# Relative scores per query position in four column groups, and softmax rows six to a partition

## The chip, the cores and the metric

One NeuronCore of a Trainium2 chip runs the kernel. The metric is device time in microseconds (us), lower is better. The profile is one execution on the same core.

## The reference, cut to what matters

64 sequences of 81 tokens (49 image patches and 32 text tokens, width 256) pass a token embedding, an attention of 16 heads, a mixture of attention experts and a mixture of feed-forward experts. The change touches the third part only:

```python
gates = _topk_gates(x @ gate_w, 2)                        # 8 experts
q = (einsum('bsd,edh->bseh', x, q_w) + q_b) * HD ** -0.5  # HD = 128
k = x @ k_w + k_b;  v = x @ v_w + v_b
scores = einsum('bqeh,bkh->beqk', q, k)
rel_s  = einsum('bqeh,rh->beqr', q, rel_table)            # 129 relative positions
rel_idx = clip(pos[None, :] - pos[:, None], -64, 64) + 64
scores = scores + take_along_axis(rel_s, rel_idx[None, None], axis=-1)
p = softmax(scores)
ctx = einsum('beqk,bkh->bqeh', p, v)
out = einsum('bqeh,ehd,bqe->bqd', ctx, o_w, gates) + gates @ o_b
```

All of this is float32.

## The kernel before

The sequences go in 16 groups of four (GT = 4 x 81 = 324 tokens). The engines' programs are written by hand, each with its own order and its own semaphore waits; nothing reorders them. `loop` runs a first iteration, 14 equal ones and a last one. Iteration g does the attentions of group g and, spread between them, the feed-forward experts of group g - 1: `fill(n)` emits the next n of 32 units ("up" or "down" products of one expert, L550 to L552 and L564 to L567), so that TensorE has work while another engine finishes something. It also starts group g + 1 (`patches`, `embeddings`, `token_major`). The first iteration has no units; the last has no next group, and then does the feed-forward of its own group.

The stage that the change rewrites begins after the query projections of the eight experts (L725) and ends with the products of the softmax and the values (`ctx_product`, L763). It runs thus for each sequence b of the four:

- `s2_scores` (L741): the 648 rows (expert, query) of a sequence lie 108 to a partition tile, six tiles. Each tile is multiplied with `krel`, 81 keys beside 161 relative positions, 242 columns. Two tiles fill a PSUM bank.
- `s2_out` on ScalarE (L1021) and VectorE (L1403) copies keys' and relative scores to `sr`.
- `rel_store` (L423) writes the relative scores to DRAM (`rel_scratch`), and `rel_back` (L410) reads them back skewed, so that each query row gets the 81 positions it needs (`relb`): six transfers a sequence. All transfers but the output's are issued by SyncE (SP), in order.
- sum (L1440, or L1152 on GpSimd), maximum, subtraction, exponential, total and factor (L1408, L1413, L1422), then transposes (`p2_transposes`, L752) and `ctx_product`.

The gates of the attention experts are transposed (`gates1_transposed`, L782), go through DRAM (L430, L434), come back as 24 rows and are transposed once more (L802) to stand beside the softmax rows. The projection weights `moa_ow` are loaded (L418) into the room of the query weights, for `moa_output` (L771). `patches` (L479) of the next group lies between the scores and the first softmax transposes.

Of the kernel before, what the change touches and what calls it, by code (L numbers as in the profile page):

```python
# [21 lines left out]
ALU = mybir.AluOpType  # L22
# [22 lines left out]
KW = T + RW  # L45
# [6 lines left out]
FIRST_STEPS, BODY_STEPS = 2, 37  # L52
FILL_PROJ, FILL_LN = 2, 6
SR_FILLS = (0, 1, 1, 1)


PIECES = [(e, q, (e * T + q) // PT, (e * T + q) % PT, min(T - q, PT - (e * T + q) % PT))
          for e in range(EA // 2) for q in range(T) if q == 0 or (e * T + q) % PT == 0]
# [15 lines left out]
def build(nc, A, out):  # L74
    ctx = ExitStack()
    with ctx:
# [70 lines left out]
        krel = sb("krel", [128, NB, KW])  # L147
# [6 lines left out]
        sr_q8 = sb("sr", [128, NB, NP, KW])  # L154
        sr = sr_q8[0:PT]


        q8 = sr_q8[:].rearrange("p b e t -> p (b e t)")[:, 0:DC * HR * GT].rearrange("p (c b h) -> p c b h", c=DC, b=NB)

        normed1 = sr_q8[0:TT].rearrange("p b e t -> p (b e t)")[:, 0:NT * D].rearrange("p (n d) -> p n d", n=NT)  # L160
# [53 lines left out]
        rel_dram = nc.dram_tensor("rel_scratch", [NB, EA * T, RW], F32, kind="Internal")  # L214
# [23 lines left out]
        rel_out = [signal(f"rel_out{b}", 16) for b in range(NB)]  # L238
        relb_in = [signal(f"relb_in{b}", 16 * len(PIECES)) for b in range(NB)]
# [20 lines left out]
        gp_ps = signal("gp_ps")  # L260
        sr_ps = signal("sr_ps", 3 * NB)
# [24 lines left out]
        sr_act = signal("sr_act", 2 * NB)  # L286
# [26 lines left out]
        sr_dve = signal("sr_dve", 2 * NB)  # L313
# [12 lines left out]
        s2_add = signal("s2_add", NB - 1)  # L326
# [22 lines left out]
        def _(sp):  # L349
# [27 lines left out]
            def body(g, do_b, do_next):  # L377
# [26 lines left out]
                def rel_back(b):  # L404

                    sp.wait_ge(rel_out[b].sem, rel_out[b].at(g, 16))
                    for e, q, tile, row, rows in PIECES:
                        skewed = bass.AP(tensor=rel_dram, offset=(b * EA * T + e * T + q) * RW + T - 1 - q,
                                         ap=[[RW - 1, rows], [EA // 2 * T * RW, 2], [1, T]])
                        sp.dma_start(relb[row:row + rows, b, tile:tile + NP // 2 + 1:NP // 2, :],  # L410
                                     skewed).then_inc(relb_in[b].sem, 16)

# [4 lines left out]
                sp.wait_ge(qe_ps.sem, qe_ps.at(g, EA))  # L417
                sp.dma_start(turns[:, :], A["moa_ow"]).then_inc(moa_ow_in.sem, 16)  # L418
                def rel_store(b):

                    sp.wait_ge(sr_act.sem, sr_act.at(g, 2 * b + 2))
                    sp.wait_ge(sr_dve.sem, sr_dve.at(g, 2 * b + 2))
                    sp.dma_start(rel_dram.ap()[b].rearrange("(i p) r -> p i r", p=PT),  # L423
                                 sr[:, b, :, T:KW]).then_inc(rel_out[b].sem, 16)

                fill(SR_FILLS[0])
                rel_store(0)
                rel_store(1)
# [3 lines left out]
                rel_back(0)  # L432
                sp.wait_ge(gates_out.sem, gates_out.at(g, 16))
                sp.dma_start(gate_rows[:, :], bass.AP(tensor=gate_dram, offset=0,  # L434
                                                      ap=[[PT, NB * NP], [1, PT]])).then_inc(gates_in.sem, 16)
                fill(SR_FILLS[1])
                rel_store(2)
                rel_back(1)
                fill(SR_FILLS[2])
                rel_store(3)  # L440
                rel_back(2)
                fill(SR_FILLS[3])
                rel_back(3)
# [1138 lines left out]
```

## Time and profile before

| what | us |
|---|---|
| median of 3 runs (1962.97 to 1973.93) | 1970.33 |
| the profiled execution | 1973.15 |
| its span, first to last instruction | 1971.3 |
| TensorE busy | 1847.0 (94%) |
| VectorE, ScalarE, GpSimd busy | 1150.8, 783.4, 366.8 |
| mean granted TensorE clock | 0.977 |

TensorE is "PE" in the rows (its weight loads "PEld"), VectorE DVE, ScalarE ACT, GpSimd POOL. A float32 matmul appears as two records. Times within an iteration are read from the one whose query projections end at 924.81 us; iterations repeat every 117.13 us.

### The profile page before, as it was taken

The numbers are of one execution on the slowest core, as the hardware profiler recorded it, in microseconds if no ns is written. First come the engines' busy times: TensorE is split into PE (matmuls) and PEld (weight loads), VectorE is DVE, ScalarE is ACT, GpSimd is POOL, SyncE is SP. The second block draws the span as 40 slices with busy tenths as digits, with TensorE's granted clock in tenths as the row PEclk, the third lists the DMA queues.
The fourth block names the chain that finished last, engine by engine and source line by source line (L and its number), as shares of the span: only waits on it lengthen the run. The fifth ranks groups of instructions, "written<-read, shape, count | busy, mean of one in ns | idle before, by whom it ended". The sixth has DMA issues, their size and how long they took to land.

```text
span 1971.3 us, 40610 instructions
## 1 busy us (share of the span) xinstructions
PE 1847.0 (94%) x15072; PEld 1527.9 (78%) x15072; DVE 1150.8 (58%) x3027; ACT 783.4 (40%) x1697; POOL 366.8 (19%) x342
## 2 busy tenths in 40 slices
PE   6689999999999999999999999999999999999987
PEld 5567878787787878778787887878778787787867
DVE  3637565574755647565574756557565574756544
ACT  2234443344433434443444434434443344434432
POOL 1112121121302112120211312113120211302110
PEclk8589999999999999999999999999999999999998
DMA  3322312233131232313223231222313123231222
GB/s 106 93 73 70 97 46 78 61 82 84 50 110 32 75 83 81 94 46 89 56 76 83 76 94 41 81 66 75 92 49 96 46 76 83 74 93 31 76 61 61
DMA packets 154126, 144.74 MB, mean 73 GB/s; under 512 B 70753, under 2 KB 141802, under 8 KB 149866
## 3 DMA queue, kind: packets, MB, share of 16 engines
q1 hardware_dynamic: 152042, 136.84, 26.1%
q10 hardware_dynamic: 1920, 5.31, 0.8%
q8 instruction: 152, 2.49, 0.5%
q14 instruction: 12, 0.10, 0.0%
HBM read 109.60 MB, written 32.51 MB: 72 GB/s over the span
## 4 chain that ended last, share of the span: by engine, by line
PE 66%; issue 16%; DVE 8%; POOL 3%; ACT 3%; DMA 2%; SPq 1%; POOLq 0%; DVEq 0%; ACTq 0%
PE pa L771 7%; PE pa L725 6%; PE pa L741 6%; PE pa L626 3%; PE p_acc L564 3%; PE pa L514 3%; PE p_up L550 3%; PE pa L763 3%; PE pa L639 3%; PE p_up L551 3%; PE p_up L552 3%; PE pa L526 2%; PE p_acc L566 2%; PE p_acc L567 2%; PE pa L479 2%
## 5 line engine op out<-in xcount | busy, mean ns | idle before, releaser
L1297 DVE SCALAR_TENSOR_TENSOR gated<-p_up,ff_b,gate 128x324 f32<-128x324 f32 x256 | 141.3, 552 | 229.3 <-PE p_up L552 223.1
L564 PE MATMUL p_acc<-hid_hi,w_hi 128*128 128x324 f32 x512 | 198.3, 387 | 12.0 <-DVE hid_lo L1265 11.1
L550 PE MATMUL p_up<-xn_hi,w_hi 128*128 128x324 f32 x512 | 186.5, 364 | 0.0
L937 ACT ACTIVATE hid_hi<-gated 128x324 fp32r<-128x324 f32 x256 | 120.5, 471 | 166.0 <-DVE gated L1297 93.8
L1142 POOL TENSOR_TENSOR scores_room<-scores_room,s2max 108x486 f32<-108x486 f32 x128 | 128.5, 1004 | 293.1 <-DVE s2max L1354 293.1
L771 PE MATMUL pa<-turns,ctxT 128*108 128x256 f32 x768 | 175.3, 382 | 1.7 <-ACT ctxT L1038 1.7
L741 PE MATMUL pa<-krel,qeT 128*108 128x242 f32 x768 | 168.3, 369 | 0.0
L1265 DVE SCALAR_TENSOR_TENSOR hid_lo<-gated,hid_hi 128x324 fp32r<-128x324 f32 x256 | 152.4, 595 | 17.6 <-ACT hid_hi L937 17.6
L1152 POOL TENSOR_TENSOR sr<-sr,scores_room 108x486 f32<-108x486 f32 x48 | 56.3, 1174 | 568.0 <-DMA scores_room<-rel_scratch 568.0
L551 PE MATMUL p_up<-xn_hi,w_lo 128*128 128x324 f32 x512 | 161.0, 314 | 0.0
L552 PE MATMUL p_up<-xn_lo,w_hi 128*128 128x324 f32 x512 | 160.0, 313 | 0.0
L566 PE MATMUL p_acc<-hid_hi,w_lo 128*128 128x324 f32 x512 | 159.5, 311 | 0.0
L567 PE MATMUL p_acc<-hid_lo,w_hi 128*128 128x324 f32 x512 | 159.2, 311 | 0.0
L771 PEld LDWEIGHTS pa<-turns,ctxT 128*108 128x108 f32 x768 | 130.8, 174 | 32.6 <-issue 3.1
L1126 POOL TENSOR_TENSOR rstd<-vareps,neg_half 108x3 f32<-108x3 f32 (+1 forms) x48 | 48.6, 1013 | 573.5 <-DVE vareps L1208 370.4
L741 PEld LDWEIGHTS pa<-krel,qeT 128*108 128x108 f32 x768 | 130.8, 173 | 25.2
L1403 DVE COPY sr<-pa 108x484 f32<-108x484 f32 x64 | 42.2, 659 | 172.3 <-PE pa L741 172.3
L725 PE MATMUL pa<-nT,turns 128*128 128x324 f32 x512 | 142.2, 436 | 0.0
L970 ACT ACTIVATE p1T<-pa 81x432 f32<-81x432 f32 x192 | 94.8, 524 | 88.6 <-PE pa L639 88.1
L564 PEld LDWEIGHTS p_acc<-hid_hi,w_hi 128*128 128x128 f32 x512 | 96.7, 189 | 41.1 <-issue 14.0
L725 PEld LDWEIGHTS pa<-nT,turns 128*128 128x128 f32 x512 | 96.0, 190 | 39.6
L1021 ACT ACTIVATE sr<-pa 108x484 f32<-108x484 f32 x128 | 73.5, 574 | 102.9 <-PE pa L741 102.8
(170 smaller groups left out, 3769.8 us busy)
## 6 DMA issues: line engine op xcount, KB each, us to landing
gate<-gate_scratch SPq DMA_DIRECT2D x224, 162.0 KB, 3.3
rel_scratch<-sr SPq DMA_DIRECT2D x64, 407.5 KB
turns<-moa_qw_in SPq DMA_DIRECT2D x16, 1024.0 KB, 6.6
turns<-moa_ow_in SPq DMA_DIRECT2D x16, 1024.0 KB, 4.8
xT<-x_in SPq DMA_DIRECT2D x16, 588.0 KB, 5.1
turns<-alibi_in SPq DMA_DIRECT2D x16, 410.1 KB
scores_room<-rel_scratch SPq DMA_DIRECT2D x128, 51.3 KB
out<-src ACTq DMA_DIRECT2D x16, 324.0 KB
```

The source lines that it names most:

```text
L550: mm(up, w1_hi[:, e, c, :], xn2_hi[:, c, :], start=(c == 0), stop=False)
L551: mm(up, w1_lo[:, e, c, :], xn2_hi[:, c, :], start=False, stop=False)
L552: last = mm(up, w1_hi[:, e, c, :], xn2_lo[:, c, :], start=False, stop=(c == DC - 1))
L564: mm(p_acc[m][:, 0:GT], w2_hi[:, e, cols], hid_hi[:, e % 2, :], start=(e == 0), stop=False)
L566: mm(p_acc[m][:, 0:GT], w2_lo[:, e, cols], hid_hi[:, e % 2, :], start=False, stop=False)
L567: last = mm(p_acc[m][:, 0:GT], w2_hi[:, e, cols], hid_lo[:, e % 2, :], start=False, stop=False)
L725: last = mm(pa[i][:, 0:GT], moa_qw[:, c, e, :], nT[:, c, :], start=(c == 0), stop=(c == DC - 1))
L741: last = mm(pa[n % 4][0:PT, i * KW:(i + 1) * KW], qeT[:, b, (2 * j + i) * PT:(2 * j + i + 1) * PT], krel[:, b, :], start=True, stop=True)
L771: mm(dst, ctxT[:, e, t * TT:(t + 1) * TT], moa_ow[:, e, :], start=(e == 0), stop=False)
L1142: nc.gpsimd.tensor_tensor(s1[:, b % 2, c], s1[:, b % 2, c], s1max[:, b % 2, c].unsqueeze(2).broadcast_to((PT, NP, T)), ALU.subtract).then_ ...
L1265: V.scalar_tensor_tensor(hid_lo[:, e % 2, :], gated[:, e % 2, :], 0.0, hid_hi[:, e % 2, :].bitcast(F32), ALU.max, ALU.subtract).then_inc(h ...
L1297: V.scalar_tensor_tensor(gated[:, e % 2, :], p_up[e % 2][:, 0:GT], ff_b1[:, e:e + 1], gate[:, e % RING, :], ALU.add, ALU.mult).then_inc(hi ...
```

## The change

The 161 relative positions are no longer computed for every row. `rel_scores` takes one query position at a time: its 32 rows (4 sequences x 8 experts) are the stationary operand, read from `qeT` with a step of 81 elements, and exactly the 81 table columns that this position needs are the moving one. Four positions go to the four groups of 32 columns of the array, and up to six sets of four stand side by side in a bank. So what goes to DRAM is already aligned, [4, 8, 81, 81], and comes back as plain rows. The 648 softmax rows lie six to a partition in DRAM order, so `s2_scores` reads its stationary operand with a step of six elements, and the copy of the transposed softmax (`p2_out`) writes with that step. The gates come back in the same layout with no second transpose. VectorE adds the returned scores straight onto the PSUM banks (`s2_add`) for all four sequences; before, GpSimd added three of them. The projection weights load after the read-back. The gate transposes move ahead of the scores, and the section has four units where it had three. `patches` waits for the sums that free its banks.

```diff
-FIRST_STEPS, BODY_STEPS = 2, 37
+FIRST_STEPS, BODY_STEPS = 2, 36
-SR_FILLS = (0, 1, 1, 1)
+SR_FILLS = (0, 3, 1)
+RJ = 4
+RQ = -(-T // RJ)
+PER_BANK = 512 // T
+REL_BANKS = [(i, min(PER_BANK, RQ - i), len([j for j in range(RJ) if RQ * j + i < T])) for i in range(0, RQ, PER_BANK)]
-        rel_dram = nc.dram_tensor("rel_scratch", [NB, EA * T, RW], F32, kind="Internal")
+        rel_dram = nc.dram_tensor("rel_scratch", [NB, EA, T, T], F32, kind="Internal")
 # SP
-                sp.wait_ge(qe_ps.sem, qe_ps.at(g, EA))
-                sp.dma_start(turns[:, :], A["moa_ow"]).then_inc(moa_ow_in.sem, 16)
-                rel_store(0)
-                rel_store(1)
                 sp.wait_ge(g1T_act.sem, g1T_act.at(g, 1))
                 sp.dma_start(gate_dram ..., gates1T ...).then_inc(gates_out.sem, 16)
-                rel_back(0)
+                for n, (first, count, groups) in enumerate(REL_BANKS):
+                    if n % 2 == 0:
+                        sp.wait_ge(rel_act.sem, rel_act.at(g, n // 2 + 1))
+                    else:
+                        sp.wait_ge(rel_dve.sem, rel_dve.at(g, n // 2 + 1))
+                    sp.dma_start(bass.AP(tensor=rel_dram, offset=first * T, ap=[[RQ * T, groups], [T * T, 32], [1, count * T]]),
+                                 rel_rows[0:32 * groups, first * T:(first + count) * T]).then_inc(rel_out.sem, 16)
                 sp.wait_ge(gates_out.sem, gates_out.at(g, 16))
+                sp.dma_start(gate_pairs[:, :, :], bass.AP(tensor=gate_dram, offset=0,
+                                                          ap=[[NP, PT], [EA * T, NB], [1, NP]])).then_inc(gates_in.sem, 16)
+                sp.wait_ge(rel_out.sem, rel_out.at(g, 16 * len(REL_BANKS)))
+                for b in range(NB):
+                    sp.dma_start(relb[:, b].rearrange("p i t -> p (i t)"), rel_dram.ap()[b].rearrange("e q k -> (e q k)").rearrange(
+                        "(p n) -> p n", p=PT)).then_inc(relb_in[b].sem, 16)
+                sp.dma_start(turns[:, :], A["moa_ow"]).then_inc(moa_ow_in.sem, 16)
+                fill(SR_FILLS[1] + SR_FILLS[2])
 # PE
+                def rel_scores(n):
+                    first, count, groups = REL_BANKS[n]
+                    for i in range(count):
+                        for j in range(groups):
+                            q = RQ * j + first + i
+                            last = mm(pa[n][32 * j:32 * j + 32, i * T:(i + 1) * T],
+                                      qeT[:].rearrange("p b (e t) -> p (b e) t", t=T)[:, :, q],
+                                      rel_table[:, T - 1 - q:2 * T - 1 - q], start=True, stop=True)
+                    last.then_inc(rel_ps.sem, 1)
                 def s2_scores(b):
+                    # waits for the copy of bank b's relative scores
+                    for i in range(NP):
+                        last = mm(pa[b][0:PT, i * T:(i + 1) * T], qeT[:, b, i:EA * T:NP],
+                                  k2T[:, b * T:(b + 1) * T], start=True, stop=True)
+                    last.then_inc(sr_ps.sem, 1)
                 def ctx_product(b, i):
-                    pe.wait_ge(p2T_act.sem, p2T_act.at(g, 2 * b + i + 1))
+                    pe.wait_ge(p2T_act.sem, p2T_act.at(g, 2 * b + 2))
+                gates1_transposed()
+                pe.wait_ge(qe_act.sem, qe_act.at(g, EA))
+                pe.wait_ge(g1T_act.sem, g1T_act.at(g, 1))
                 fill(SR_FILLS[0])
+                for n in range(len(REL_BANKS)):
+                    rel_scores(n)
+                for b in range(NB):
+                    s2_scores(b)
                 fill(SR_FILLS[1])
+                if do_next:
+                    for m in range(DC):
+                        pe.wait_ge(s2_sum.sem, s2_sum.at(g, m + 1))
+                        patches(g + 1, (m,))
                 fill(SR_FILLS[2])
+                pe.wait_ge(s2_sum.sem, s2_sum.at(g, NB))
 # ACT: exp of the gates after query e == 1; then g1T copy, rel_out_of(0), rel_out_of(2), fill(3), s2_soft(0), hidden, fill(1)
 # DVE
+                rel_out_of(1)
+                rel_out_of(3)
                 fill(SR_FILLS[1])
+                s2_add(0)
+                s2_top(0)
+                s2_add(1)
                 s2_total(0)
                 s2_factor(0)
                 s2_top(1)
+                s2_add(2)
+                s2_add(3)
                 if do_next:
                     hidden(g + 1)
+                fill(SR_FILLS[2])
                 fill(1)
```

## Rows read from the trace of the kernel before

**Rows 1.** The page: busy time of each engine, share of the span, instructions

```profile
PE 1847.0 (94%) x15072; PEld 1527.9 (78%) x15072; DVE 1150.8 (58%) x3027; ACT 783.4 (40%) x1697; POOL 366.8 (19%) x342
```

**Rows 2.** Windows by stage: stretch, length, busy time (records), PE clock, DMA share, GB/s

```profile
924.81:942.42 17.61, 17.61 (x100) 15.49 (x100) 7.88 (x18) 7.97 (x16) 0.94 (x1) 1.00 0.63 171
942.42:948.56 6.14, 3.85 (x23) 3.05 (x21) 4.79 (x10) 3.47 (x8) 2.66 (x3) 1.00 0.51 119
948.56:977.54 28.98, 28.62 (x151) 22.47 (x151) 13.92 (x40) 8.77 (x20) 3.93 (x4) 1.00 0.10 27
```

**Rows 3.** Chain of waits, one iteration: start, length, line and records

```profile
924.81 2.45 PE pa L741 x12
927.40 0.15 PE p_acc L566
938.12 1.99 PE pa L479 x12
940.11 0.29 PE pa L802 x2
984.16 1.06 PE p_acc L857 x12
998.14 0.70 PE pa L652 x32
998.85 0.56 PE pa L660 x32
```

**Rows 4.** Timeline, one iteration: start, length, instruction, idle before and releaser

```profile
931.30 0.43 ACT L1049 ACTIVATE nT<-p_up 8x324 f32<-8x324 f32 x1
936.98 0.67 DVE L1440 TENSOR_TENSOR sr<-sr,scores_room 108x486 f32<-108x486 f32 x1 [1.05 <-DMA scores_room<-rel_scratch]
940.95 0.67 DVE L1422 TENSOR_TENSOR sr<-sr,s2fac 108x486 f32<-108x486 f32 x1
943.42 0.51 PE L752 MATMUL pa<-ident,sr 108*81 108x108 f32 x3 [0.55 <-ACT normed_room L890]
946.86 1.65 DVE L1422 TENSOR_TENSOR sr<-sr,s2fac 108x486 f32<-108x486 f32 x1
948.56 0.60 PE L752 MATMUL pa<-ident,sr 108*81 108x108 f32 x4 [1.74 <-DVE sr L1422]
974.41 1.06 DVE L1213 TENSOR_SCALAR sr<-h_new,meanvar,rstd 108x256 f32<-108x256 f32 x3 [0.97 <-POOL rstd L1126]
```

**Rows 5.** DMA issues: transfer, count, KB each, median us from issue to landing

```profile
gate_scratch<-g_rows SPq DMA_DIRECT2D x16, 20.2 KB, 1.5
```

**Rows 6.** Windows of half a microsecond in five transfers; last columns: DMA share, GB/s

```profile
928.00:928.50 0.50, 0.50 (x5) 0.44 (x4) 0.42 (x3) 0.24 (x1) 0.00 (x0) 1.00 1.11 442
933.50:934.00 0.50, 0.50 (x4) 0.46 (x3) 0.35 (x1) 0.07 (x1) 0.00 (x0) 1.00 0.77 200
934.50:935.00 0.50, 0.50 (x4) 0.47 (x4) 0.02 (x1) 0.01 (x1) 0.00 (x0) 1.00 0.49 84
976.25:976.75 0.50, 0.50 (x4) 0.35 (x3) 0.50 (x3) 0.24 (x1) 0.00 (x0) 1.00 0.72 295
983.50:984.00 0.50, 0.50 (x4) 0.32 (x2) 0.50 (x1) 0.50 (x2) 0.50 (x2) 1.00 0.74 252
```

**Rows 7.** Windows around two idle stretches of TensorE; the clock is third from last

```profile
81.30:86.00 4.70, 0.00 (x0) 0.00 (x0) 3.10 (x13) 0.00 (x0) 1.33 (x1) 0.72 0.01 3
86.00:93.00 7.00, 6.23 (x28) 5.04 (x29) 0.80 (x2) 0.79 (x2) 0.00 (x0) 0.50 0.00 0
1882.00:1885.00 3.00, 0.05 (x1) 0.08 (x2) 2.63 (x7) 0.70 (x2) 0.00 (x0) 1.00 0.61 135
1885.80:1889.00 3.20, 3.20 (x11) 2.59 (x10) 1.97 (x4) 1.37 (x4) 1.39 (x2) 0.50 0.60 148
```

**Rows 8.** First and last iteration: second softmax transposes, and first output projection

```profile
127.03 1.37 PE L752 MATMUL pa<-ident,sr 108*81 108x108 f32 x6 [3.54 <-DVE sr L1422]
1894.68 3.67 PE pa L771 x16
```

More of the change, by code:

```diff
@@ L237, in build @@
         txt_in = signal("txt_in", 16 * DC)
-        rel_out = [signal(f"rel_out{b}", 16) for b in range(NB)]
-        relb_in = [signal(f"relb_in{b}", 16 * len(PIECES)) for b in range(NB)]
+        rel_out = signal("rel_out", 16 * len(REL_BANKS))
+        relb_in = [signal(f"relb_in{b}", 16) for b in range(NB)]
         gates_out = signal("gates_out", 16)
@@ L312, in build @@
         gates1_dve = signal("gates1_dve")
[L313 removed]
+        rel_dve = signal("rel_dve", 2)
+        s2_sum = signal("s2_sum", NB)
         s2_max = signal("s2_max", NB - 1)
@@ L456, in _ @@
             sp.wait_ge(out_free.sem, 16 * (G + 1))
-            for b in range(NB):
-                sp.wait_ge(rel_out[b].sem, 16 * G)
+            sp.wait_ge(rel_out.sem, 16 * len(REL_BANKS) * G)
             sp.wait_ge(gates_out.sem, 16 * G)
@@ L1015, in body, with rel_out_of @@
                        bias=moa_qb[:, e:e + 1]).then_inc(qe_act.sem, 1)
-                def s2_out(b):
-                    for j in (0, 2):
-                        act.wait_ge(sr_ps.sem, sr_ps.at(g, 3 * b + j + 1))
-                        A_(sr[:, b, 2 * j:2 * j + 2, :], pa[(3 * b + j) % 4][0:PT, 0:2 * KW].rearrange("p (i k) -> p i k", i=2),
-                           ACT.Copy).then_inc(sr_act.sem, 1)
+                    if e == 1:
+                        act.wait_ge(less_dve.sem, less_dve.at(g, 1))
+                        A_(gexp[0:T, 0:NB * (EA + 1)], less[0:T, 0:NB * (EA + 1)], ACT.Exp).then_inc(gexp_act.sem, 1)
+                def rel_out_of(n):
+                    first, count, groups = REL_BANKS[n]
+                    act.wait_ge(rel_ps.sem, rel_ps.at(g, n + 1))
+                    A_(rel_rows[0:32 * groups, first * T:(first + count) * T], pa[n][0:32 * groups, 0:count * T],
+                       ACT.Copy).then_inc(rel_act.sem, 1)
                 def s2_soft(b):
@@ L1161, in body @@
                 for b in range(1, NB):
-                    s2_sum(b)
                     s2_less_max(b)
@@ L1400, in body, with rel_out_of @@
                 dve.wait_ge(lg_dve.sem, lg_dve.at(g, 1))
-                def s2_out(b):
-                    dve.wait_ge(sr_ps.sem, sr_ps.at(g, 3 * b + 2))
-                    V.tensor_copy(sr[:, b, 2:4, :], pa[(3 * b + 1) % 4][0:PT, 0:2 * KW].rearrange("p (i k) -> p i k", i=2)
-                                  ).then_inc(sr_dve.sem, 2)
-                def s2_top(b):
-                    dve.wait_ge(s2_add.sem, s2_add.at(g, b))
-                    V.tensor_reduce(s2max[:, b, :], sr[:, b, :, 0:T], AX.X, ALU.max).then_inc(s2_max.sem, 1)
+                def rel_out_of(n):
+                    first, count, groups = REL_BANKS[n]
+                    dve.wait_ge(rel_ps.sem, rel_ps.at(g, n + 1))
+                    V.tensor_copy(rel_rows[0:32 * groups, first * T:(first + count) * T],
+                                  pa[n][0:32 * groups, 0:count * T]).then_inc(rel_dve.sem, 1)
@@ new lines, in s2_add @@
+                def s2_add(b):
+                    dve.wait_ge(sr_ps.sem, sr_ps.at(g, b + 1))
+                    dve.wait_ge(relb_in[b].sem, relb_in[b].at(g, 16))
+                    V.tensor_tensor(sr[:, b], pa[b][0:PT, 0:NP * T].rearrange("p (i t) -> p i t", i=NP), relb[:, b],
+                                    ALU.add).then_inc(s2_sum.sem, 1)
+                def s2_top(b):
+                    dve.wait_ge(s2_sum.sem, s2_sum.at(g, b + 1))
+                    last = V.tensor_reduce(s2max[:, b, :], sr[:, b], AX.X, ALU.max)
+                    if b == 0:
+                        step(g, last)
+                        V.tensor_tensor(sr[:, 0], sr[:, 0], s2max[:, 0].unsqueeze(2).broadcast_to((PT, NP, T)),
+                                        ALU.subtract).then_inc(s2_first.sem, 1)
+                    else:
+                        last.then_inc(s2_max.sem, 1)
```

144 lines of the change are left out of this document (35 added, 109 removed).

## The prediction

> **What bounds the kernel now.** I read the page's busy line first: TensorE is busy 1847 of 1971 us [rows 1], so a change pays only if TensorE's own work or its idle gaps shrink. Then the iteration cut into stages [rows 2]: in the stage of the scores, 17.61 us from the end of the query projections to the first softmax transposes, TensorE is busy throughout. Behind it, up to the second sequence's transposes, it is busy 3.85 of 6.14 us; the gaps are 0.55 us for ScalarE and 1.74 us for the softmax of the second sequence [rows 4]. After that 28.62 of 28.98 us are busy. Then the chain, for the prices of TensorE's work at full clock [rows 3], and the short DMA windows [rows 6], since the change makes a round trip through DRAM the only thing that lets the stage go on. Below, zero is the end of the query projections (924.81 us in the rows). Today the first transposes start at +17.6 and the second sequence's at +23.75, with three and then two units of feed-forward between.
>
> **TensorE's own work.** Removed: 48 records of L741; twelve take 2.45 us, so 9.8 us; and L802, 0.29 us. Added, first, the relative scores: 81 matmuls, 162 records of 32 stationary and 81 moving columns in four column groups. L652 and L660 have this very shape: 32 records in 0.70 and 0.56 us, 22 and 17.5 ns each [rows 3]. I take 20 ns, so 3.2 us (2.8 to 3.6). Second, the key scores: 48 records with 108 stationary and 81 moving columns. Nearest is L857, 108 stationary and 16 moving, twelve in 1.06 us, 88 ns each; 81 moving columns alone would be 242/81 times shorter than L741's 204 ns, 68 ns, so the loading of the weights sets it: 48 x 88 ns = 4.2 us. In all 10.1 us go and 7.4 come, 2.7 us less an iteration.
>
> No row shows a stationary operand read with a step. From below the bound is no cost (the engine is not faster with a step); from above I take doubled loading, which is twice the two prices: 3.2 and 4.2 us more. I take no cost, since the rows have only contiguous loads of these sizes, and keep the other end. The Trainium skill (SBUF — State Buffer, Door 1: The DMA port swizzle) says that full bandwidth wants at least two hits in a 16-byte line and that each crossing to a new line pays a penalty. Both steps here (24 and 324 bytes) cross at every element. It gives no size; no run here shows it yet. By it the work comes to more than is removed.
>
> **The order and the waits, on full clock.** The gate transposes (L782) run 0 to 0.66. They used to be followed by scores; now TensorE waits for ScalarE's copy (0.43 us, [rows 4]) and stands about 0.5 us. The eighth query copy is done by then. Relative scores run 1.2 to 4.4, key scores to 8.6. The banks' copies (0.57 us on ScalarE, 0.66 on VectorE, the same size as now) keep up. Three units at six records of 0.15 us, 0.9 each [rows 3], fill TensorE to +11.3. Then `patches` needs `s2_sum` of the first sequence. All hangs on when the scores are back.
>
> **The round trip.** The first bank is copied at +2.75 and stored. What does a store take? The share of busy DMA engines in a transfer goes with its row count [rows 6]: 128 rows (the output weights, with a store beside it) 1.11 at 442 GB/s; 108 rows 0.77, 0.72 and 0.74, that is 12 of 16; pieces of 27, 54 and 81 rows (L410) 0.49, against 9 of 16. 12 and 9 are the largest counts up to 16 that divide these rows. So a transfer is cut evenly along its outermost dimension. The new store has 128 partitions on the SBUF side, but its DRAM pattern is [4 groups, 32, 486]: outermost count 4 (3 for the last bank). No row has sides that differ. Bounds: 4 engines or 16. I take 4, because a cut must be equal on both sides and only 4 divides both. The Trainium skill (DMA: Bandwidth & Descriptors, Why a DMA increments its semaphore by 16 and not by 1) states this: the largest count up to 16 that divides the slowest dimension of both patterns. The 12 of 16 in the rows agree; for unequal sides no row here shows it, and the sum by it is the one below.
>
> One engine stores 252/12 = 21 GB/s with rows of 3 KB (the output) and 200/12 = 17 GB/s with 644-byte rows; it loads 295/12 = 25 GB/s with 3.9 KB rows [rows 6]. With 1944-byte rows I take 20.5. A full bank is 128 x 1944 = 248,832 bytes: over 4 engines 3.0 us. Three of them go through the same 4 engines, 9.1 us; the last, 93,312 bytes over 3 engines, 1.6 us. Issue to landing without data is 1.5 us [rows 5]. So the stores are in DRAM at 2.75 + 1.5 + 10.7 = +14.9. The read-back of one sequence, 209,952 bytes in 108 rows at 295 GB/s, takes 0.7 + 1.5 us: +17.1. The gates' small transfers go ahead of or among the stores and are needed later. VectorE adds (0.67) to +17.8.
>
> So TensorE stands from +11.3 to +17.8, 6.5 us. It does not do so at full clock. After 4.70 us of idleness the granted clock was 0.50 for the 7.0 us that followed, and after 3 us idle it was 0.50 for 3.2 us [rows 7]: level 1.2 instead of 2.4 GHz, work lost 3.5 and 1.6 us. I take 2.5 us. `patches` (2.2 + 2.2) and the fourth unit (0.9) then end at 17.8 + 5.3 + 2.5 = +25.6. VectorE's side is earlier: from L1440 to the end of L1422 it takes 4.64 us today [rows 4] and again, then one maximum and two sums, +23.8.
>
> **After the first transposes.** The 0.55 and 1.74 us gaps go: `hidden` is long done, GpSimd no longer adds (L1152), and VectorE's L1422 then takes 0.67 us and not 1.65 (beside GpSimd's sum, [rows 4]). The second sequence's transposes follow the first after the 3.85 us that TensorE is busy there, not after 6.14 [rows 2]. The stepped write of `p2_out` (0.43 us, nothing taken; at double it would reach 0.6 us past its unit) is hidden by the unit in front of `ctx_product`, as is the wait for both halves. `moa_ow`, issued near +16, lands about +22 behind the read-back; L771 needs it at +33. The moved unit is missing from the end of the iteration, where the normalisation is done at 975.47 [rows 4] and its transposes start at 977.54, the end of the third window [rows 2], 2 us later; so it costs nothing and counts as 0.9 us gained.
>
> **The sum.** Per middle iteration: first transposes 25.6 - 17.6 = +8.0; unit -0.9; gaps -2.3; together +4.8 us, 14 times: +67. First iteration: no units, TensorE idle from +8.6, first transposes at 17.8 + 4.4 + 2.5 = +24.7, second at about +28.6; today at +23.3 after 3.54 us idle [rows 8], behind which half clock costs some 3.4: +2. Last iteration: no `patches`; first transposes at +23.8, the first output projection 3.85 + 3.85 + 2.5 later, +34.0, today +26.5 [rows 8]; less 0.9: +6.6. Setting up the table needs nine copies fewer under weight loads: 0. Sum +76 on 1973.15, the profiled execution's own time, which is 2.8 above the median: 2049, less 2.8 gives 2046 us. Own range: at 25 GB/s an engine the trip is 1.9 us shorter, and 1.6 us lost to the clock is 0.9 less, +2.0 an iteration, 2006; at 17 GB/s and 3.5 us it is +8, 2093.
>
> **Rivals.**
> - *Sixteen engines* take the stores (the cut goes by the 128 partitions). At 16 x 20.5 GB/s a bank takes 0.8 us, and issue sets the pace: last copy +4.9, in DRAM +7.1, back at +9.3, summed at +10.0, before TensorE has done its units. Transposes at 11.3 + 5.3 = +16.6: -1.0 - 0.9 - 2.3 = -4.2 an iteration, some -69 in all, 1901 (1885 to 1925). For it: the SBUF side looks like any full store. Against: [rows 6] show equal cuts. It is decided by whether the stores land before +9. Chance 0.25.
> - *Sixteen engines, and stepped loads take double.* 7.4 us more on TensorE, less 0.8 hidden at most: +2.4 to +3.2 an iteration, about 2012 (1995 to 2025). For it speaks only that no row has a stepped load. Chance 0.07. The rule on 16-byte lines in the Trainium skill (SBUF — State Buffer, Door 1: The DMA port swizzle) points to this outcome where stores are quick. With four engines the same 7.4 us falls in the idle stretch, ends it and with it the half clock: 11.3 + 7.4 + 5.3 = +24.0, about 2025, inside my range.
> - *The cut is by four but the idle time is short* (stores overlap better, the clock holds): up to 25 GB/s and no clock loss, +0.4 an iteration, 1975. Chance 0.05.
> - The forecast: 0.63.
>
> **How the numbers follow.** 2046 is the likeliest case's. Its own range is 2006 to 2093; the cases of the other sign hold a quarter, so a range for 8 in 10 must reach down to them: 1890 to 2093. This kernel's measurement can tell about 0.5% (10 us) from no change. Faster: the sixteen-engine case and a bit, 0.26. Within: 0.05. Slower: 0.69.
>
> **What would show it.** In windows of the stores: a DMA share near 0.25 at 80 GB/s for some 10 us (right), or near 1.0 at 300 for 2 to 3 us (wrong). In the chain: `rel_scratch` ahead of `s2_add(0)`. Before L479's successor: 6 us idle on a releaser DVE sum, and clock 0.50 behind it. PE records of the relative scores 20 ns apart and of the key scores 88 ns; twice that shows the stepped loads. Before the second sequence's transposes: no idle. Above all the engine count would make the prediction wrong, then the clock.

## The result and the profile after

The changed kernel takes 2133.1 us (median of 4 runs, 2124.6 to 2137.9), the kernel before 1967.9 us beside it: a ratio of 1.083 (95% interval 1.080 to 1.085). The forecast was slower, at 2046; the time lies 40 us above the upper end of its range. Line numbers from here on are those of the kernel after.

The page of the kernel after, busy time and clock slices (tenths), answers to [rows 1]:

```profile
PE 1938.0 (91%) x17632; PEld 1624.5 (77%) x17632; DVE 1139.5 (54%) x3018; ACT 761.7 (36%) x1601; POOL 306.5 (14%) x294
...
PEclk7669999999999999999999999999999999999988
...
DMA packets 89102, 131.73 MB, mean 62 GB/s; under 512 B 32593, under 2 KB 76762, under 8 KB 84826
```

TensorE was to have some 2.7 us less work in each iteration; it is busy 91 us more. Two stages of one iteration (windows; columns as in [rows 2]): the scores, then up to the second sequence's transposes.

```profile
999.71:1025.37 25.66, 22.65 (x266) 21.70 (x267) 8.02 (x16) 5.15 (x11) 1.00 (x1) 0.80 0.38 121
1025.37:1030.00 4.63, 3.94 (x23) 3.08 (x23) 3.02 (x9) 3.11 (x6) 0.00 (x0) 1.00 0.21 39
```

The scores take 25.66 us, 0.06 more than the forecast said, but by another composition: TensorE is busy 22.65 of them, not idle for 6.5, and the clock is 0.80 in the mean. The chain of waits of this stretch (start, length, line, records; compare [rows 3]):

```profile
999.71 0.67 PE p_up L772 x8
1000.40 0.44 ACT nT L1030
...
1000.97 2.75 PE pa L720 x141
1003.72 0.92 issue
1004.64 0.71 PE pa L720 x21
1005.35 9.28 PE pa L732 x48
...
1017.68 0.21 PE p_up L538
1018.07 0.10 DVE gated L1273
...
1018.54 0.48 DVE hid_lo L1241
1019.03 0.58 DVE sr L1387
```

The relative scores (L720) run at 2.75/141 = 19.5 ns a record, as forecast, except for 0.92 us of "issue" in their midst. The key scores (L732) take 9.28 us for 48 records, 193 ns each, where 88 was forecast. The first sum (L1387) stands behind VectorE's own feed-forward work (L1273, L1241), which waited for TensorE's units: not the data come last here, but TensorE. The SP queue and the DMA windows show that the data were nearly as late. Timeline of the SP queue, then windows over the stores (last three columns: clock, DMA share, GB/s):

```profile
1002.72 4.27 SPq L420 DMA_DIRECT2D rel_scratch<-sr  x4
1007.11 1.08 SPq L423 DMA_DIRECT2D gate_pairs<-gate_scratch  x1
1015.51 1.55 SPq L427 DMA_DIRECT2D scores_room<-rel_scratch  x4
```

```profile
1004.64:1006.64 2.00, 2.00 (x28) 1.91 (x29) 0.41 (x1) 0.58 (x1) 0.00 (x0) 1.00 0.24 57
1008.00:1012.00 4.00, 4.00 (x24) 4.00 (x22) 0.00 (x0) 0.00 (x0) 0.00 (x0) 0.50 0.31 97
```

The DMA share is 0.24 and 0.31 where [rows 6] have 0.72 to 1.11 for full transfers: the stores go over four engines, at 97/4 = 24 GB/s each with the gates' small transfer among them. The read-back is issued at +15.8; +14.9 was forecast for the stores' landing. In the second window the clock is 0.50 although TensorE has not stood for a whole microsecond since the query projections.

The groups by line (busy us, mean ns of one): loads and matmuls of the key scores, and ScalarE's copy of the transposed probabilities. The second fence is that copy in the kernel before.

```profile
L732 PE MATMUL pa<-k2T,qeT 128*108 128x81 f32 x768 | 149.6, 376 | 0.0
L732 PEld LDWEIGHTS pa<-k2T,qeT 128*108 128x108 f32 x768 | 146.2, 283 | 1.5
L761 PEld LDWEIGHTS pa<-turns,ctxT 128*108 128x108 f32 x768 | 133.0, 177 | 32.3 <-issue 1.8
L1020 ACT ACTIVATE p1T<-pa 81x324 f32<-81x324 f32 x128 | 88.0, 797 | 75.6 <-PE pa L742 75.5
```

```profile
L1034 ACT ACTIVATE p1T<-pa 81x324 f32<-81x324 f32 x128 | 50.2, 430 | 57.7 <-PE pa L752 57.5
```

A load of 108 columns takes 283 ns with a step of 24 bytes and 177 without (L761); the stepped copy takes 797 ns instead of 430. TensorE's waits over the whole span (total, times, longest):

```profile
PE pa L612 <- issue: 30.4, 17, 2.7
PE pa L465 <- DVE sr L1387: 17.1, 15, 4.7
PE pa L753 <- ACT p1T L1020: 15.7, 47, 1.1
PE pa L742 <- DVE sr L1387: 13.1, 15, 6.1
PE pa L720 <- issue: 13.1, 15, 1.1
```

The largest is at a line that the change does not touch, L612, the first score matmuls of an iteration. Timeline there, behind the jump back of the loop:

```profile
1070.51 0.69 PE L612 MATMUL pa<-qeT,sr 64*108 64x81 f32 x9
1073.80 0.99 PE L612 MATMUL pa<-qeT,sr 64*108 64x81 f32 x15 [2.60 <-issue]
```

and the same scores (L626 there) in the kernel before:

```profile
988.66 1.37 PE L626 MATMUL pa<-qeT,sr 64*108 64x81 f32 x24
989.96 0.78 PE L595 MATMUL p_acc<-ident,gparts 108*80 108x108 f32 x6
990.67 0.79 PE L626 MATMUL pa<-qeT,sr 64*108 64x81 f32 x10
991.80 0.80 PE L626 MATMUL pa<-qeT,sr 64*108 64x81 f32 x12 [0.33 <-issue]
```

TensorE stands 2.60 us with nothing to wait for that the profile names. The kernel before stands 0.24 to 0.46 us there, behind 8 of its 13 jumps. The second iteration, which is entered without a jump, has no such stand:

```profile
182.42 1.37 PE L612 MATMUL pa<-qeT,sr 64*108 64x81 f32 x24
183.72 0.78 PE L581 MATMUL p_acc<-ident,gparts 108*80 108x108 f32 x6
```

The last iteration, which is also entered without a jump, has none either; all 13 that are entered by one have it, 2.03 to 2.65 us each. Behind 4 of the 13 the granted clock then falls to half. The iteration shown is one of the four (third from last column):

```profile
1076.00:1083.00 7.00, 7.00 (x41) 6.08 (x40) 4.87 (x9) 2.91 (x7) 3.99 (x4) 0.53 0.53 135
```

Where the 151.4 us between the two profiled executions lie, cut at the ends of the query projections: 1.6 before the first, 13.8 up to the second, 14 intervals of 126.79 instead of 117.73 us (127), 9.0 behind the last. The forecast had 67 for the 14 intervals, 2 for the first iteration, 6.6 for the last.

### The profile page after: what moved, and what is told of

Read it like the earlier page. It is cut to its first block, busy times and chain, and to the rows that moved or that the text cites. A ratio compares the mean times of both kernels' runs of the same rounds, so it can differ in the third digit from the quotient of the medians.

```text
span 2122.7 us, 45111 instructions
## 1 busy us (share of the span) xinstructions
PE 1938.0 (91%) x17632; PEld 1624.5 (77%) x17632; DVE 1139.5 (54%) x3018; ACT 761.7 (36%) x1601; POOL 306.5 (14%) x294
## 4 chain that ended last, share of the span: by engine, by line
PE 75%; DVE 10%; ACT 6%; issue 6%; DMA 2%; DVEq 0%; POOL 0%; SPq 0%; ACTq 0%; POOLq 0%
PE pa L761 8%; PE pa L711 7%; PE pa L732 6%; PE pa L612 4%; PE pa L500 4%; PE pa L753 4%; PE p_acc L550 3%; PE pa L625 3%; PE p_up L536 3%; PE pa L512 3%; PE p_up L537 3%; PE pa L720 3%; PE p_up L538 3%; ACT p1T L1020 2%; PE p_acc L552 2%
## 5 line engine op out<-in xcount | busy, mean ns | idle before, releaser
L1273 DVE SCALAR_TENSOR_TENSOR gated<-p_up,ff_b,gate 128x324 f32<-128x324 f32 x256 | 141.1, 551 | 290.5 <-PE p_up L538 285.7
L1241 DVE SCALAR_TENSOR_TENSOR hid_lo<-gated,hid_hi 128x324 fp32r<-128x324 f32 x256 | 156.6, 612 | 102.9 <-ACT hid_hi L921 102.9
L536 PE MATMUL p_up<-xn_hi,w_hi 128*128 128x324 f32 x512 | 197.3, 385 | 0.0
L761 PE MATMUL pa<-turns,ctxT 128*108 128x256 f32 x768 | 178.3, 386 | 0.7 <-ACT ctxT L1025 0.6
L537 PE MATMUL p_up<-xn_hi,w_lo 128*128 128x324 f32 x512 | 167.3, 327 | 0.0
L1134 POOL TENSOR_TENSOR sr<-sr,s2max 108x486 f32<-108x486 f32 x48 | 48.0, 999 | 815.3 <-DVE s2max L1392 815.3
L552 PE MATMUL p_acc<-hid_hi,w_lo 128*128 128x324 f32 x512 | 165.4, 323 | 0.0
L538 PE MATMUL p_up<-xn_lo,w_hi 128*128 128x324 f32 x512 | 165.3, 323 | 0.0
L761 PEld LDWEIGHTS pa<-turns,ctxT 128*108 128x108 f32 x768 | 133.0, 177 | 32.3 <-issue 1.8
L732 PE MATMUL pa<-k2T,qeT 128*108 128x81 f32 x768 | 149.6, 376 | 0.0
L732 PEld LDWEIGHTS pa<-k2T,qeT 128*108 128x108 f32 x768 | 146.2, 283 | 1.5
L550 PEld LDWEIGHTS p_acc<-hid_hi,w_hi 128*128 128x128 f32 x512 | 102.4, 200 | 37.6 <-issue 14.5
L612 PE MATMUL pa<-qeT,sr 64*108 64x81 f32 x1536 | 97.3, 272 | 37.1 <-issue 30.4
L612 PEld LDWEIGHTS pa<-qeT,sr 64*108 64x108 f32 x1536 | 85.4, 181 | 54.1 <-issue 39.4
```

The source lines that it names most:

```text
L536: mm(up, w1_hi[:, e, c, :], xn2_hi[:, c, :], start=(c == 0), stop=False)
L537: mm(up, w1_lo[:, e, c, :], xn2_hi[:, c, :], start=False, stop=False)
L538: last = mm(up, w1_hi[:, e, c, :], xn2_lo[:, c, :], start=False, stop=(c == DC - 1))
L550: mm(p_acc[m][:, 0:GT], w2_hi[:, e, cols], hid_hi[:, e % 2, :], start=(e == 0), stop=False)
L552: mm(p_acc[m][:, 0:GT], w2_lo[:, e, cols], hid_hi[:, e % 2, :], start=False, stop=False)
L612: last = mm(pa[2 * (b % 2) + r][0:PT, n * T:(n + 1) * T], q8[half, c, b, i * PT:(i + 1) * PT], kT[half, c, b * T:(b + 1) * T], start=True, ...
```

## The experiments

All in one table. "Place" is the number of TensorE's instruction at which the loop starts. The next three columns are means over the middle iterations, from the end of the query projections: first and second softmax transposes, first scores of the next iteration; then the interval from one end of the projections to the next. "Half clock" is what is lost, the sum of (1 - clock) x time, in the scores and from the loop's start to the next projections, as a mean over the 14 intervals.

```
run                          median  ratio (95%)            place  T1st   T2nd   loop   interval  half clock
before                       1967.9                         1650   17.8   23.6   64.2   117.7    0 / 0
after                        2133.1  1.083 (1.080-1.085)    1970   25.6   30.3   70.7   126.8    3.9 / 0.9
a_16_engines                 2129.7  1.080 (1.078-1.081)    1970   25.6   30.2   70.7   127.8    4.1 / 2.3
b_contiguous_keys            2177.8  1.103 (1.101-1.106)    1970   26.6   31.1   71.7   130.9    3.8 / 4.7
c_both                       2109.5  1.068 (1.065-1.071)    1970   22.3   26.9   67.3   126.5    1.2 / 4.6
d_short_body                 2151.6  1.090 (1.087-1.093)    1706   25.1   29.7   70.3   129.0    3.4 / 4.4
e_loop_shifted               2081.7  1.057 (1.055-1.058)    2018   25.5   30.1   70.6   123.8    3.5 / 0
f_before_shifted             2038.2  1.035 (1.030-1.040)    1714   17.6   23.5   64.0   122.5    0 / 3.9
g_both_shifted               2032.8  1.031 (1.028-1.034)    2018   22.6   27.2   67.8   120.9    1.7 / 0
h_plain_p2_copy              2151.6  1.091 (1.088-1.094)    1970   25.6   30.3   70.1   129.2    4.6 / 4.7
i_shifted_16_engines         2073.3  1.048 (1.045-1.050)    2018   25.2   29.8   70.3   123.5    3.3 / 0
j_shifted_contiguous_keys    2099.5  1.060 (1.058-1.063)    2018   27.0   31.5   72.1   125.2    4.0 / 0
k_shifted_plain_p2_copy      2067.7  1.044 (1.042-1.047)    2018   25.5   30.1   70.0   123.1    3.9 / 0
l_before_behind_boundary     1976.3  0.9985 (0.997-1.000)   1762   17.6   23.3   64.0   117.2    0 / 0
```

Ratios are to the kernel before on the same chip; its own median there was between 1967.9 and 1979.2 us, so runs of different groups are compared by ratio.

**First group: the two suspects of the scores' stage, and the length of the loop's body.**

*a_16_engines.* Each bank is stored in pieces whose outermost count, 32, both sides share:

```diff
-sp.dma_start(bass.AP(tensor=rel_dram, offset=first * T, ap=[[RQ * T, groups], [T * T, 32], [1, count * T]]),
-             rel_rows[0:32 * groups, first * T:(first + count) * T])
+for j in range(groups):
+    sp.dma_start(bass.AP(tensor=rel_dram, offset=(RQ * j + first) * T, ap=[[T * T, 32], [1, count * T]]),
+                 rel_rows[32 * j:32 * j + 32, first * T:(first + count) * T])
```

> The changed kernel with each bank's store cut into one transfer per column group, 32 rows on both sides, so 16 DMA engines take part instead of 4 (15 issues instead of 4). Nothing else differs. Trip theory (the forecast's: TensorE waits for the DRAM round trip): the scores are back 6 to 8 us earlier and the time falls by 60 to 100 us, to 2035 to 2075. Load theory (the key scores' stepped weight loads hold TensorE until just after the data is back anyway): stores land near +9 instead of +15.8 and yet the time falls by less than 20 us.

*b_contiguous_keys.* The key scores read their weights without a step:

```diff
-last = mm(pa[b][0:PT, i * T:(i + 1) * T], qeT[:, b, i:EA * T:NP],
+last = mm(pa[b][0:PT, i * T:(i + 1) * T], qeT[:, b, i * PT:(i + 1) * PT],
```

> The changed kernel, only the stationary operand of the key scores is read contiguously (108 neighbouring columns instead of every sixth), so each softmax row gets another row's key scores; the work is the same. Load theory: key score records go from 193 to 88-90 ns apart, 9.3 to 4.3 us an iteration; the units end near +13, and now TensorE stands about 5 us for the store over 4 engines, so that the first softmax transposes come no more than 1.5 us earlier and the time falls by less than 25 us. Rival (the step costs nothing; the 193 ns are the half clock's): spacing stays near 193 ns and nothing changes.

*c_both* has both edits.

> Both edits together: 16 engines for the stores and contiguous loads in the key scores (rows exchanged as in the run with that edit alone). If loads and round trip cover each other, this gains far more than the two single runs together: first softmax transposes near +18 instead of +25.7, about -7.5 us an iteration and -105 us in all, near 2030, and no half clock in this stage. If a third thing holds the stage, it stays above 2090.

*d_short_body* replaces the narrow matmuls of a bank by one wide matmul per column group. It takes the rows of the group's first query position and columns of `qeT` in place of the table, so the relative scores are not those of the reference. The loop's body falls from 2276 to 2012 instructions.

```diff
-for i in range(count):
-    for j in range(groups):
-        q = RQ * j + first + i
-        last = mm(pa[n][32 * j:32 * j + 32, i * T:(i + 1) * T], ..., rel_table[:, T - 1 - q:2 * T - 1 - q])
+for j in range(groups):
+    last = mm(pa[n][32 * j:32 * j + 32, 0:count * T], ..., qeT[:, 0, 0:count * T])
```

> The changed kernel with the relative scores done as 15 wide matmuls (486 columns, 4 column groups) instead of 81 narrow ones, on other columns in place of the table: about the same TensorE time, 66 matmuls fewer in the loop body, each four instructions. Body-length theory (the loop body no longer fits what TensorE's instruction store holds, so each jump back waits for a fetch): the 2.0 to 2.6 us stand in the ninth record of L612 shrinks to the 0.3 us it was before, the half clock behind it goes, 4 to 6 us an iteration, -60 to -85 us. Rival (place of the loop's start in the code): the stand moves or stays, changes by under 1 us unless by luck.

One of the four did what was expected: with sixteen engines the read-back is issued at +12.4 instead of +15.8 us, and yet the first sum is done at +19.8 against +19.9 and the first transposes start at +25.6 as before, since TensorE's own work is as late. In c_both, without that work, the first sum is done at +15.8. The other three were misses, all on the same side; of c_both the second branch came true, that a third thing holds the time above 2090. Contiguous key loads cost 45 us instead of saving some; both edits together bring the first transposes 3.3 us forward, and yet only 0.3 us of that arrives in the interval; the shortened body still stands 1.8 to 2.5 us and is slower than the kernel after. The table shows where it goes: from the loop's start to the next projections the kernel before takes 117.7 - 64.2 = 53.5 us, after 56.1, b and c 59.2, d 58.7. The stand takes 1.8 to 2.7 us of this, and the half clock behind it (last column of the table) covers the rest.

**Second group: is it the length of the body or the place where the loop starts?** The stands gave the hint. In the kernel after it comes 22 instructions behind the loop's start (place 1970), in d_short_body about 28 behind (1706), in the kernel before, as the 0.33 us shown above, about 86 behind (1650). Counted from the last multiple of 256 (modulo 256) these are one place, near 200. TensorE goes on there 2.7 to 3.3 us after the first record behind the jump in all three. The edit is a few matmuls ahead of the loop, where TensorE waits for weights anyway:

```diff
 patches(0)
+for _ in range(12):   # 16 in f_before_shifted, 28 in l_before_behind_boundary
+    mm(p_acc[0][:, 0:8], tok_w1[:, 0, 0:128], tok_w1[:, 0, 0:8], start=True, stop=True)
 pe.wait_ge(w_early.sem, W_EARLY)
```

> The kernel after with 12 small matmuls (48 of TensorE's instructions) ahead of its loop, while it waits for the weights; nothing else changes. In the four traces so far TensorE stands at one and the same place modulo 256 instructions of its program: 22 instructions past the loop's start in the kernel after (start at instruction 1971, stand near 1993), some 28 past it in the shortened kernel (1706, near 1735), in each case 3.1 to 3.3 us after the jump back; in the kernel before the same place lies 86 instructions past the start and the stand is 0.3 us, also 3.05 us after the jump. Theory P (placement: the instructions behind the next multiple of 256 arrive 3.1 us after the jump): the loop now starts just behind that place, the stand of 2.0 to 2.6 us goes in every iteration, and the half clock behind it (0 to 3.4 us of work lost) mostly with it: 14 x 2.3 to 4.5 us, time 2070 to 2100 us. Theory L (the stand comes from the length of the body, 2276 instructions against 1955): it stays, 2125 to 2140 us.

> The kernel before with 16 small matmuls (64 of TensorE's instructions) ahead of its loop, so that the loop starts at the same place modulo 256 (178) as in the kernel after; body unchanged at 1955 instructions. Theory P: TensorE stands some 2.3 us, 3.1 us after each jump back, and a half clock may follow: 14 x 2 to 4.5 us on the kernel before, 1995 to 2035 us. Theory L: nothing changes, 1965 to 1980 us.

> The kernel of c_both (stores over 16 engines, key scores with contiguous loads; its output is not the reference's since the rows of keys and relative scores do not match) with the 48 instructions ahead of the loop. It shows what the change costs once all three suspected causes are gone. Theory P: 14 x 2.3 to 6 us off c_both's 2109, so 2025 to 2080 us, T of the first transposes still 21.3 us behind the query projections (round trip through DRAM, 17.6 in the kernel before), which leaves 3 us or so an iteration over the kernel before. Theory L: 2100 to 2115 us.

*h_plain_p2_copy* writes the copy as before the change:

```diff
-A_(p2T.rearrange("k (p i) -> k i p", i=NP)[:, NP // 2 * i:NP // 2 * (i + 1)],
-   pa[i][0:T, 0:4 * T].rearrange("k (i p) -> k i p", p=PT), ACT.Copy)
+A_(p2T[:, 4 * i * T:4 * (i + 1) * T], pa[i][0:T, 0:4 * T], ACT.Copy)
```

> The kernel after, with ScalarE's copies of the transposed probabilities written contiguously as before the change (the columns then stand in another order than the context product reads, so the output differs). The copy took 796 ns with its 24-byte step against 429 ns in the kernel before, and TensorE waited for it 15.7 us in 47 places. Theory 1 (the stepped write costs what TensorE waits): copies at 430 ns, waits of L753 gone or down to 2 us, 10 to 16 us off, 2117 to 2123 us. Rival (the wait is hidden again later, or it goes to the context product's wait for both halves): within 5 us of the kernel after, 2128 to 2138 us.

The place decides. In e_loop_shifted none of the 13 jumps has a stand at that place, in f_before_shifted all 13 have, 1.93 to 2.78 us. Forty-eight instructions ahead of the loop take 51 us off the changed kernel (2133.1 to 2081.7, on two chips; ratio 1.083 to 1.057), and 64 put 67 us on the kernel before, with no other edit; that last is 3 us more than its expectation allowed. Loop start in e_loop_shifted, and in f_before_shifted with the windows around it (third from last: clock):

```profile
1045.31 1.37 PE L612 MATMUL pa<-qeT,sr 64*108 64x81 f32 x24 [0.24 <-issue]
1046.61 0.78 PE L581 MATMUL p_acc<-ident,gparts 108*80 108x108 f32 x6
1047.33 1.37 PE L612 MATMUL pa<-qeT,sr 64*108 64x81 f32 x24
```

```profile
1023.68 0.70 PE L626 MATMUL pa<-qeT,sr 64*108 64x81 f32 x9
1026.56 1.73 PE L626 MATMUL pa<-qeT,sr 64*108 64x81 f32 x15 [2.19 <-issue]
```

```profile
1022.00:1026.00 4.00, 2.38 (x18) 1.47 (x16) 2.02 (x13) 1.32 (x3) 0.00 (x0) 1.00 0.02 4
1026.00:1036.00 10.00, 9.44 (x58) 8.16 (x59) 5.46 (x9) 3.21 (x7) 3.00 (x3) 0.51 0.27 72
```

The kernel before now stands behind its ninth record, exactly as the kernel after does, and the clock falls to half behind 12 of the 13 stands. The stand within the relative scores obeys the same grid. It comes behind 141 records in the kernel after. With 48 instructions ahead of the loop it comes behind 117, 24 records (48 instructions) earlier. In the first iteration, whose code lies elsewhere, it moves from record 159 to 135. The rows are those of e_loop_shifted:

```profile
976.26 2.33 PE L720 MATMUL pa<-rel_table,qeT 128*32 128x81 f32 x117 [0.61 <-ACT nT L1032]
979.86 1.13 PE L720 MATMUL pa<-rel_table,qeT 128*32 128x81 f32 x45 [1.28 <-issue]
```

The Trainium skill (Runtime: NRT & Kernel Launch, Instruction fetch mechanics) says that instructions are fetched in blocks of 256, one after the other, and that a taken branch to a target that isn't at hand forces a fetch. The spacing agrees with the shifts of 48, 64 and 264 instructions seen here. The page holds that crossing a block is "mostly hidden"; behind a jump it is 1.8 to 2.8 us here, and among 162 records of 20 ns 0.3 to 1.6 us.

The kept traces show the fetch itself. They hold the packets of the instruction queue, q8. The profile's page sums them up: packets, MB, share. First the kernel after, then e_loop_shifted:

```profile
q8 instruction: 169, 2.77, 0.5%
```

```profile
q8 instruction: 156, 2.56, 0.5%
```

Each packet has 16,384 bytes, and e_loop_shifted, whose loop starts just behind the place, needs 13 fewer. At the jump shown above the branch instruction lasts from 1066.66 to 1070.25 us (0.08 us where the loop is left and it isn't taken). Matmuls that TensorE has in its queue cover nearly all of it: 16 records of L512. One packet comes within it, from 1067.69 to 1068.88. The next one runs from 1071.44 to 1072.32, and TensorE goes on at 1073.80. This order holds everywhere: in all 91 stands of seven runs at the loop's start (after, a, b, c, d, f and h) and the 8 of the kernel before, TensorE goes on 1.2 to 1.6 us after such a packet has landed. It is the same for the stands within the relative scores. So these stands are waits for code.

h_plain_p2_copy was a miss: the wait for the copy fell to 1.7 us in all, and the time rose by 18 us, with half clock behind every loop start.

**Third group: the same questions where the loop's start is out of the way.**

> e_loop_shifted with the relative scores stored in rows of 32 (15 stores an iteration, each over 16 DMA engines; the loop's start stays behind the multiple of 256). Theory A (two causes share one stretch: with stepped key loads TensorE itself is busy to about +17.5 or, at half clock, +19, and `patches` follow; with stores over four engines the sums come at about +19): taking one away leaves the other, first transposes at 24 to 25.3 (25.1 in e_loop_shifted), 2065 to 2085 us, against 2081.7. Rival (with the loop's stand gone the stores set the stage by themselves): the sum would then come at about +15.5 as in g_both_shifted, first transposes at 22, 14 x 3 us off, 2035 to 2045.

> e_loop_shifted with contiguous loads of the key scores' weights (the rows of keys and relative scores then do not match, so the output differs). Theory A: TensorE ends its work 5 us earlier and then waits for the stores over four engines: first transposes at 25 to 27, the clock falls behind the idle time instead of before it; 2070 to 2095 us. Rival (stepped loads set the stage by themselves): first transposes at 21 to 22, 2030 to 2045 us.

> e_loop_shifted with ScalarE's copies of the transposed probabilities written contiguously (the context product then reads the columns in another order, so the output differs). In h_plain_p2_copy the same edit took the wait for the copies from 15.5 to 1.7 us and yet the time rose by 18 us, while the clock was at half after the loop's stand in every iteration. Theory 1 (the copy costs its 14 us, and the rise came from the stand and the clock behind it): without the stand the edit gives 10 to 16 us, 2065 to 2073 us. Rival (less idle time there makes the clock fall elsewhere by itself): 2080 to 2100 us.

> The kernel before with 28 small matmuls (112 of TensorE's instructions) ahead of its loop: the loop starts at instruction 1762, as far behind the place of the stands as in e_loop_shifted. The kernel before stands 0.3 to 0.46 us there in 14 iterations and now should not: 4 to 6 us off, 1963 to 1968 us. Rival (the 0.3 us are covered by later waits, or the stand only moves to the next multiple): 1969 to 1975 us.

i and k came within what was expected, j 4 us above it. The four corners: interval with stepped loads and four engines 123.8 us; sixteen engines alone 123.5; contiguous loads alone 125.2; both 120.9. Each cause covers the other. The ratios, which take out the chip, say nearly the same: against e, i is 0.9% lower, j 0.4% higher, g 2.4% lower. In j_shifted_contiguous_keys the key scores' records start 96 ns apart, 4.6 us in all (88 were forecast for such loads), and TensorE then does what the prediction described:

```profile
989.64 4.79 PE L732 MATMUL pa<-k2T,qeT 128*108 128x81 f32 x48
...
1003.29 6.78 PE L465 MATMUL pa<-xT,tok_w 128*128 128x196 f32 x24 [6.13 <-DVE sr L1389]
```

```profile
996.85:1003.29 6.44, 0.30 (x4) 0.04 (x2) 1.33 (x4) 0.47 (x1) 0.00 (x0) 0.87 0.48 134
1003.29:1010.00 6.71, 6.71 (x25) 6.71 (x26) 5.46 (x11) 1.35 (x3) 1.00 (x1) 0.61 0.63 225
```

Idle for 6.1 us (forecast 6.5), and then 0.39 x 6.71 = 2.6 us lost to the clock (forecast 2.5). With both causes gone the round trip still holds the first transposes at 22.6 us, now because SP takes some 8 us to issue 15 stores, most at 0.42 us each and one of them at 1.2 to 2.2 (g_both_shifted):

```profile
963.18 8.35 SPq L422 DMA_DIRECT2D rel_scratch<-sr  x15
971.65 0.31 SPq L425 DMA_DIRECT2D gate_pairs<-gate_scratch  x1
972.68 1.54 SPq L429 DMA_DIRECT2D scores_room<-rel_scratch  x4
```

The read-back is then issued at +12.4 and the first sum is done at +15.9; the prediction's rival with sixteen engines had +7.1 and +10.0, so its 1901 us were out of reach too. The change stays 3.1% behind the kernel before even without the three causes. The copy without a step (k) now gives what was expected: 0.64 us an iteration, 10 us between the profiled executions and 14 between the medians (by the ratios 1.2%, but the kernel before was spread over 1973.5 to 1987.0 on that chip). The kernel before with its loop behind the boundary (l) loses its 0.3 us stands. At 1976.3 us it lies above both expected ranges, because the kernel before took 1979.2 on that chip; the ratio is 0.9985, about 3 us. The 8 stands of the kernel before sum to 2.7 us, which would fit. The interval falls by more, 0.55 us, but the two traces come from different chips and their spans are 1971.3 and 1972.3 us, so that fall isn't shown to come from the stands. It is the only version that is not slower.

## Why the prediction was wrong

The direction held, and in the scores' stage so did the stores over four engines and the half clock. The size did not, and most of what was missing is in no step of the prediction: it has no term for where the loop's code lies.

- **The cut over four engines** was right (share 0.24 to 0.31; read-back issued at +15.8 against +14.9), and so was the first transposes' time, +25.6 in the mean as forecast. But that agreement is partly luck: the sum has idle time and a clock loss behind it, the profile a stretch of slow loads and a clock loss within it. j_shifted_contiguous_keys is the case as it was summed, and it came to 27.0: the first sum was done at +19.5, not +17.8. Of these 1.7 us the stores make 0.9 and the read-back with the sum 0.8.
- **"I take no cost" for stepped loads** fell for the key scores: 193 ns a record for 88, 5 us more in the stage. For the relative scores, 32 columns in four column groups, it held (19.5 ns). The slow load cost no time of its own: with the stores over four engines, contiguous loads are even 1.4 us an iteration slower (j against e). The prediction had this as a remark on a rival (the 7.4 us "fall in the idle stretch"). The slot that it took from is the one that sixteen engines would have freed, which is why a_16_engines gained nothing.
- **The failed step is the sum "+4.8 us, 14 times"**, which was made from work and semaphores alone. It put nothing for the jump back of the loop. The step measured 9.06. Of the excess 4.26, 3.0 are the loop's start (after against e_loop_shifted: 126.79 and 123.78), 42 us in the span: 29.4 us of stands in 13 jumps and some 12 of half clock behind them. The other 1.25 are the difference of e_loop_shifted (6.05) from the sum: first transposes +7.7 for +8.0, the gaps before the second ones -1.2 for -2.3, the moved unit 0.0 for -0.9, and -0.4 behind the loop's start, which the sum didn't have. The change moved the loop from instruction 1650 to 1970 and so the jump's target from 86 instructions ahead of the place where TensorE has to wait for code to 22 ahead.
- **The second transposes** follow at 4.63 us, not 3.85: 0.8 an iteration, 11 us. So the idle time before them, 1.74 us in [rows 4], shrank but did not go; the softmax of the second sequence still ends last. It is 4.63 with the plain copy too.
- **"Nothing taken" for the stepped write** of the copy: it is nearly double (797 for 430 ns), which the text had as its other end, with 0.6 us past its unit. TensorE waits 15.7 us for it; k_shifted_plain_p2_copy gets 0.64 us an iteration back. The unit that was moved gives about what was forecast, 0.7 for 0.9 us: from the second transposes to the loop's start k takes 39.9 us where the kernel before takes 40.6; in e_loop_shifted (40.5) the copy eats it.
- **The first iteration** was forecast at +2 and took +15.5 in the kernel after, +12.3 in e_loop_shifted. Up to the second transposes it is +7.4 in both (30.7 for 23.3); the forecast had +5.3 there and took 3.4 off for half clock that would go. In the four windows of 25 us from 75 to 175 us the clock is 0.65, 0.76, 0.69 and 0.80, in the kernel before 0.70, 0.99, 0.81 and 1.00. So the half clock did not go, it grew. No run separates why; it stays open. **The last** was +9.0 for +6.6.

In the profiled span: 76 forecast + 42 (loop's start) + 18 (rest of the 14 intervals) + 13 (first iteration) + 2 (last) = 151. Two slips in the prediction's arithmetic change nothing: the last bank's store comes to 1.5 us, not 1.6, and its slow end to about 2091 us, not 2093.

## What to carry to other kernels

A trace of before tells work and waits, not where the new code lies: when a change alters the number of TensorE's instructions ahead of or in a loop, look in the new trace for idle time on "issue" at lines that weren't touched, first of all behind the jump back. Then try a few dozen instructions more ahead of the loop before judging the change. Where two causes cover one stretch, taking each away alone proves nothing; take both away, and do it where nothing else (here the stand behind the jump) eats the time that is freed. A removed wait can come back as half clock, so an edit is worth its interval, not its wait.

## What the runs showed that I had not expected

- After a jump back TensorE gets past one place modulo 256 instructions no sooner than 2.6 to 3.5 us behind the first record that follows the jump, in every run where that place is near. Together with the clock behind it this cost 3.0 (after against e), 4.3 (a against i), 4.7 (f against the kernel before), 5.7 (b against j), 5.6 (c against g) and 6.1 us (h against k) an iteration; each pair is from two chips, whose kernels before differ by up to 0.6%, 0.7 us an interval. The stands are alike in all, 1.8 to 2.8 us; what differs is the clock behind them (last column of the table), and why is open.
- The body's length (1955, 2012, 2276 instructions) did not matter: the first packet of code comes 0.9 to 1.6 us after the branch has begun in all of them.
- The granted clock was at 0.50 (1.2 GHz) for part of the stepped key scores in all 16 iterations. That was so in d_short_body too, where the relative scores ahead of them have no stand at all. With contiguous loads (b, c, g, j) it was at 1.00 through all key scores and fell only behind the idle time that followed. In the iteration shown, stepped records behind the first start 187 to 189 ns apart at 1.00 and 186 to 193 at 0.50, so the clock cost nothing there, but it was still at half for the units behind.
- A load of 108 columns took 283 ns with the step of 24 bytes and 175 without it in the same place (b and j); one of 32 columns in column groups showed no cost (19.5 ns a record with a step of 324 bytes, 17.5 to 22 in [rows 3] without).
